# A second layer reordered: the chain of sums on VectorE takes taps 0, 2, 4, and the small operations move between them

## The diff under test

The chain on VectorE takes taps 0, 2 and 4 and starts the sum in the buffer that GpSimd then finishes. Each of its two adds stands right behind its product. GpSimd adds the other six products one after the other, in the order 3, 1, 5, 6, 8, 7, once the chain is done, and each has a buffer of its own. On TensorE the order of spreads and convolution taps is new, the filter matmul opens the even steps, and `turn_split` stands ahead of the last spread. The small operations of VectorE and one of ScalarE are moved.

```diff
-CHAIN = (6, 7, 8)
-NPOOL = 6
+CHAIN = (0, 2, 4)
+POOL_TAPS = (3, 1, 5, 6, 8, 7)
...
-        prod0 = carve(2 * 1024).rearrange("p (n f) -> p n f", n=2)
-        prod = carve((NPOOL - 1) * 1024).rearrange("p (n f) -> p n f", n=NPOOL - 1)
-        sumb = carve(1024)
+        total = carve(2 * 1024).rearrange("p (n f) -> p n f", n=2)
+        prod = {t: carve(1024) for t in POOL_TAPS}
...
TensorE:
             for i in range(NS):
-                for t in range(TAPS):
-                    spread_filter(i, t)
-                    if i >= LAG:
-                        conv_tap(i - LAG, t)
-                    if i % 2 == 0 and i // 2 + 1 < NF:
-                        if t == 0:
-                            filters(i // 2 + 1)
-                        if t == 2:
-                            turn_filters(i // 2 + 1)
-                    if t == TAPS - 1 and i + 1 < NS:
-                        turn_split(i + 1)
+                b, f = i - LAG, i // 2 + 1
+                opens = i % 2 == 0 and f < NF
+                if opens:
+                    filters(f)
+                spread_filter(i, 0)
+                spread_filter(i, 1)
+                conv_taps(b, 0, 1)
+                spread_filter(i, 2)
+                if opens:
+                    turn_filters(f)
+                spread_filter(i, 3)
+                conv_taps(b, 2, 3)
+                spread_filter(i, 4)
+                conv_taps(b, 4)
+                spread_filter(i, 5)
+                conv_taps(b, 5, 6)
+                spread_filter(i, 6)
+                conv_taps(b, 7)
+                spread_filter(i, 7)
+                if i + 1 < NS:
+                    turn_split(i + 1)
+                spread_filter(i, 8)
+                conv_taps(b, 8)
...
ScalarE:
                 if more and not even:
                     filt_split(f)
+                    filt_split_mid(f)
                 if i:
                     leaky(i - 1)
                 if more and even:
                     filt_square(f)
-                if more and not even:
-                    filt_split_mid(f)
...
VectorE:
-                for t in range(TAPS):
-                    tap(i, t)
-                    if more and even:
-                        if t == 4:
-                            square_sum(f)
-                        if t == 6:
-                            filter_reciprocal(f)
-                        if t == 7:
-                            filter_normalise(f)
-                    if more and not even:
-                        if t == 2:
-                            split_residue(f)
-                        if t == 4:
-                            split_last(f)
-                add(i, CHAIN[1])
+                tap(i, 0)
+                if more and not even:
+                    split_residue(f)
+                tap(i, 1)
+                tap(i, 2)
+                add(i, 2)
+                tap(i, 3)
+                tap(i, 4)
+                add(i, 4)
+                tap(i, 5)
+                if more and not even:
+                    split_last(f)
+                if more and even:
+                    square_sum(f)
+                tap(i, 6)
+                if more and even:
+                    filter_reciprocal(f)
+                tap(i, 7)
+                tap(i, 8)
                 if i >= LAG:
                     final(i - LAG)
-                add(i, CHAIN[2])
+                if more and even:
+                    filter_normalise(f)
...
GpSimd:
+            def add_tap(i, k):
+
+                n, a = 256 * rows_of(i), total[:, i % 2, 0:256 * rows_of(i)]
+                t = POOL_TAPS[k]
+                pool.wait_ge(prod_done, TAPS * i + t + 1)
+                if k == 0:
+                    pool.wait_ge(chain_done, 2 * i + 2)
+                else:
+                    pool.wait_ge(pool_done, POOL_STEPS * i + k)
+                pool.tensor_tensor(a, a, prod[t][:, 0:n], ALU.add).then_inc(pool_done, 1)
...
-            for i in range(NS):
-                for o in range(POOL_STEPS):
-                    sum_step(i, o)
+            for i in range(NS + 1):
+                if i:
+                    add_tap(i - 1, 4)
+                    add_tap(i - 1, 5)
+                if i < NS:
+                    for k in range(4):
+                        add_tap(i, k)
```

More of the change, by code:

```diff
@@ L69 @@
 CF_HI, CF_MID, CF_LO = slice(1, 6, 2), slice(2, 5, 2), slice(0, 1)
-CHAIN = (6, 7, 8)
-NPOOL = 6
+CHAIN = (0, 2, 4)
+POOL_TAPS = (3, 1, 5, 6, 8, 7)
 POOL_STEPS = 6
-FREED_AT = {1: 1, 2: 5, 3: 2, 4: 3, 5: 4}
 RSLOTS = 4
@@ L510, in spread_filter @@
                     if tap in CHAIN[1:]:
-                        pe.wait_ge(chain_done, 2 * before + tap - CHAIN[0])
+                        pe.wait_ge(chain_done, 2 * before + CHAIN.index(tap))
                     else:
@@ L535, in conv_tap, with conv_taps @@
                     mm.then_inc(conv_ready, 1)
+            def conv_taps(b, *taps):
+                if b >= 0:
+                    for t in taps:
+                        conv_tap(b, t)
             pe.wait_ge(mlp_in, 16)
@@ L701, in leaky @@
                 n = rows_of(i)
-                summed = prod0[:, i % 2, 0:256 * n].rearrange("p (r w) -> p r w", w=W)
+                summed = total[:, i % 2, 0:256 * n].rearrange("p (r w) -> p r w", w=W)
                 for s in range(2):
@@ L999, in tap @@
                 dve.wait_ge(spread_ready, u + 1)
-                if t == 0 and i >= 2:
+                if t == CHAIN[0] and i >= 2:
                     dve.wait_ge(y_done, i - 1)
[L1002 to L1005, removed]
+                if t in POOL_TAPS and i:
+                    dve.wait_ge(pool_done, POOL_STEPS * (i - 1) + POOL_TAPS.index(t) + 1)
                 spread = spread_ps[u % 2][:, 0:n]
-                dst = prod0[:, i % 2, 0:n] if t == 0 else prod[:, t - 1, 0:n] if t < NPOOL \
-                    else sumb[:, 0:n] if t == CHAIN[0] else spread
+                dst = total[:, i % 2, 0:n] if t == CHAIN[0] else spread if t in CHAIN else prod[t][:, 0:n]
                 dy, dx = t // 3, t % 3
@@ L1019, in add @@
                     dve.wait_ge(chain_done, 2 * i + 1)
-                dve.tensor_tensor(sumb[:, 0:n], spread_ps[u % 2][:, 0:n], sumb[:, 0:n], ALU.add)\
-                   .then_inc(chain_done, 1)
+                a = total[:, i % 2, 0:n]
+                dve.tensor_tensor(a, spread_ps[u % 2][:, 0:n], a, ALU.add).then_inc(chain_done, 1)
             def final(b):
@@ L1238, in band_steps @@
                             tap_argument(n + 1, k)
[L1240 to L1261, removed]
+            def add_tap(i, k):
[3 more added lines that the diff above has]
+                if k == 0:
                     pool.wait_ge(chain_done, 2 * i + 2)
-                    pool.wait_ge(pool_done, done + 5)
-                    pool.tensor_tensor(a, a, sumb[:, 0:n], ALU.add).then_inc(pool_done, 1)
+                else:
+                    pool.wait_ge(pool_done, POOL_STEPS * i + k)
+                pool.tensor_tensor(a, a, prod[t][:, 0:n], ALU.add).then_inc(pool_done, 1)
             pool.memset(ones_row[:, :], 1.0).then_inc(ones_done, 1)
```

## What the kernel has to compute

```python
def _ddf_mul(x, cf, sf):            # x: B, 64, 256, 256; K = 3
    xp = jnp.pad(x, ((0, 0), (0, 0), (PAD, PAD), (PAD, PAD)))
    out = jnp.zeros_like(x)
    for t in range(K * K):
        u, v = (t // K, t % K)
        patch = xp[:, :, u:u + H, v:v + W]
        out = out + patch * cf[:, :, t, None, None] * sf[:, t:t + 1, :, :]
    return out
# _ddfpack:
sf = _filter_norm_spatial(einsum('bchw,kc->bkhw', x, Ws) + bs)      # nine values per pixel
cf = _filter_norm_channel(relu(x.mean(axis=(2, 3)) @ W1.T + b1) @ W2.T + b2, std_ch, C)
# layer 1:
out = _ddfpack(x, Ws, bs, W1, b1, W2, b2, std_ch)
out = jnp.where(out >= 0, out, 0.1 * out)
out = conv3x3(out, Wc) + bc
return x + out
```

## Baseline

| | us |
|---|---|
| median of 3 runs (lowest, highest) | 998.27 (997.21, 998.66) |
| the profiled execution's own time | 997.56 |
| its span on the slowest core (core 7) | 995.7 |
| spans of the eight cores | 989.1 to 995.7 |
| TensorE matmuls busy | 828.8 (83%) |
| VectorE busy | 836.6 (84%) |
| GpSimd busy | 744.7 (75%) |
| ScalarE busy | 433.1 (43%) |

### Profiler output for the unedited kernel

The page is one execution under the profiler, slowest core; times in us unless marked ns, Lnnn a source line. Parts: engine busy times, 40 slices in busy tenths (PEclk is TensorE's granted clock), DMA queues, the critical chain, the costliest instruction groups (busy, mean ns, idle before and its releaser), DMA issues.

```text
span 995.7 us, 18474 instructions; the slowest of 8 cores (989.1 to 995.7 us)
## 1 busy us (share of the span) xinstructions
PE 828.8 (83%) x7234; PEld 397.6 (40%) x7234; DVE 836.6 (84%) x1115; ACT 433.1 (43%) x873; POOL 744.7 (75%) x416
## 2 busy tenths in 40 slices
PE   4787888888778876467989898989898989989896
PEld 4676777777667765121222222222222222222222
DVE  3699888988988887598889989888988898889971
ACT  0667777877777786233232222323232223121210
POOL 2357877877877786298888788878888797888770
PEclk9788888988988899557999999999999999999999
DMA  8423333333331120400122222223231313222212
GB/s 202 154 87 88 96 89 88 97 91 107 118 98 45 45 56 24 95 0 1 43 70 59 64 64 64 65 50 78 46 82 43 83 45 75 53 69 59 64 43 64
DMA packets 36896, 71.31 MB, mean 72 GB/s; under 512 B 4701, under 2 KB 21598, under 8 KB 34890
## 3 DMA queue, kind: packets, MB, share of 16 engines
q1 hardware_dynamic: 36522, 69.87, 26.9%
q10 hardware_dynamic: 288, 0.27, 0.1%
HBM read 36.31 MB, written 16.78 MB: 53 GB/s over the span
## 4 chain that ended last, share of the span: by engine, by line
PE 53%; DVE 34%; issue 8%; ACT 2%; DMA 1%; POOL 1%; SPq 0%; DVEq 0%; POOLq 0%; ACTq 0%
PE bank L531 25%; PE bank L515 13%; DVE bank L1011 6%; PE bank L448 5%; PE bank L392 4%; DVE work L1027 4%; DVE work L1020 4%; DVE work L859 3%; DVE work L837 2%; PE bank L479 2%; DVE work L822 2%; DVE work L868 2%; DMA image<-in_x 1%; DVE work L796 1%; DVE work L1011 1%
## 5 line engine op out<-in xcount | busy, mean ns | idle before, releaser
L1011 DVE TENSOR_TENSOR work<-bank,image 128x1024 f32<-128x1024 f32 (+1 forms) x231 | 276.4, 1205 | 56.0 <-PE bank L515 55.9
L531 PE MATMUL bank<-image,l1c 64*64 64x512 f32 x2304 | 313.0, 618 | 12.5 <-DVE work L1027 12.5
L515 PE MATMUL bank<-work,sel_sf 108*128 108x512 bf16 x585 | 186.4, 401 | 47.4 <-ACT work L694 32.5
L448 PE MATMUL bank<-work 128*64 128x128 f32 (+1 forms) x2304 | 163.5, 295 | 24.5 <-ACT work L629 23.5
L629 ACT ACTIVATE work<-work 128x1024 f32<-128x1024 f32 x128 | 134.5, 1051 | 70.4 <-DVE work L859 68.7
L448 PEld LDWEIGHTS bank<-work 128*64 128x64 f32 x2304 | 136.9, 155 | 39.0 <-ACT work L629 28.9
L515 PEld LDWEIGHTS bank<-work,sel_sf 108*128 108x128 bf16 x585 | 35.5, 98 | 257.3 <-issue 165.1
L694 ACT ACTIVATE work<-bank 108x1024 bf16<-108x1024 bf16 (+1 forms) x33 | 33.4, 1012 | 208.9 <-PE bank L498 208.9
L1264 POOL TENSOR_TENSOR work<-work 128x1024 f32<-128x1024 f32 (+1 forms) x33 | 77.0, 2332 | 56.6 <-DVE work L1020 56.1
L859 DVE TENSOR_TENSOR work<-l0c,bank 128x1024 f32<-128x1024 f32 x83 | 99.3, 1201 | 22.4 <-PE bank L448 21.7
L531 PEld LDWEIGHTS bank<-image,l1c 64*64 64x64 f32 x2304 | 61.8, 132 | 139.2 <-issue 110.8
(11 more groups left out here) (121 smaller groups left out, 1071.0 us busy)
## 6 DMA issues: line engine op xcount, KB each, us to landing
work<-image SPq DMA_DIRECT2D x128, 128.0 KB, 2.4
out<-work SPq DMA_DIRECT2D x64, 256.0 KB, 3.3
image<-in_x SPq DMA_DIRECT2D x14, 1024.0 KB, 5.8
work<-in_xt SPq DMA_DIRECT2D x51, 256.0 KB, 3.5
work<-in_xt SPq DMA_DIRECT2D x17, 288.0 KB, 3.8
image<-in_x SPq DMA_DIRECT2D x4, 256.0 KB, 6.7
work<-in_x SPq DMA_DIRECT2D x1, 1024.0 KB, 7.4
l1c<-in_l_const SPq DMA_DIRECT2D x1, 571.5 KB
```

The costliest lines, as they stand in the source:

```text
L448: mm = pe.matmul(low_ps[m % 2][C * s:C * s + C, out_lo:out_hi], xt_sb[:, NG * q + j, s, :], moving[s][:, lo:hi], start=(j == 0), stop=(j = ...
L515: mm = pe.matmul(spread_ps[u % 2][:, 512 * k:512 * k + 512], sel_sf_sb[:, t, :], sf_st[:, i % 2, 512 * k:512 * k + 512], start=True, stop= ...
L531: mm = pe.matmul(conv_ps[C * h:C * h + C, s, :], wconv_sb[C * s:C * s + C, t, :], E[C * s:C * s + C, r0:r0 + 2, dx:dx + W], start=(t == 0) ...
L1011: dve.tensor_tensor(dst.rearrange("p (r w) -> p r w", w=W), spread.rearrange("p (r w) -> p r w", w=W), E[:, r0:r0 + rows_of(i), dx:dx + W] ...
```

## Measured

Change in run time: -4.9%.

The changed kernel takes 949.34 us (948.05 to 951.21), the kernel before, run beside it, 998.46 us (997.21 to 998.82). The ratio is 0.9512, with an interval of 0.9492 to 0.9531.

The account below looks back on a forecast made before the run. TensorE at 31.0 us was to bound two steps, VectorE near 30; 0.5 us of waits make 31.5, 2.4 less. Over 14.4 pairs 35 us go, the first and last steps give perhaps 1: 963 us, between 954 and 979.

Parts of the forecast that it names:

- The direction and the place: Whole kernel: 0.94 chance of faster, 0.03 same, 0.03 slower; most of the gain in the steady pairs of steps, 35 us.
- the change removes no work: TensorE in the steady part: its matmul work was to stay at about 31.0 us for two steps.
- TensorE's waits at the seam of two steps: Step ends: the early turn hides ScalarE's copy (1.12 us wait), and two spreads run ahead of the final (0.32 us).
- The adds in the middle: Middle of each step: VectorE's adds move there from the end, where TensorE ran ahead of them or behind.
- the last add ahead of its second spread: Step end in the kernel before: TensorE was said to wait for this add before its second spread; no size given.
- The waits of 1.12 and 0.32 us: Step end in the kernel before: TensorE waits 1.12 us for ScalarE's filter copy and 0.32 us for the final.
- VectorE's floor: VectorE in two steps: needs near 30 us, lower than its busy time and below TensorE's 31.0.
- 0.15 us extra: VectorE's adds: each of four in two steps depends on the operation just before it and costs some 0.15 us more.
- 31.5 were forecast: Steady part: two steps take 31.5 us, 2.4 less than before, with TensorE at 31.0 plus about 0.5 of waits.
- the two ends: First and last steps of the kernel: they give perhaps 1 us.
- The waits of TensorE: New order, two steps: short waits for the final in the odd step and for product 1, about 0.5 us in all.
- GpSimd's late end: Even steps: late leaky ReLU and square make VectorE wait before tap 7, some 3 us a pair, 1005 us; slower: 0.03.

## Review

### Why the prediction was wrong

The direction and the place were right, the size was not: 35 us forecast, 49 measured (998.46 to 949.34 us).

**The main cause.** The prediction said that the change removes no work and so kept TensorE at 31.0 us for two steps. That step failed. TensorE's work for two steps fell from 31.07 to 29.28 us, with the same matmuls, because the new loop puts matmuls of one kind side by side. In the kernel before, bf16 spreads (108 rows by 128 columns) and f32 convolution taps (64 by 64 tiles) alternate, and a spread with its tap takes 1.56 us. In the changed kernel's trace a spread with another 128-column matmul right behind it takes 0.44 us (700.15 to 700.59 us). A tap in a row of taps takes 0.85 us (the second of two) to 0.88 (nine in a row at the end, 7.96 us). So each change to taps and back costs 1.56 - 0.44 - 0.88 = 0.24 to 0.27 us. The new loop makes six such rounds a step and not nine: 0.7 to 0.8 us a step, 1.4 to 1.6 of the 1.79 us for two. With the taps ungrouped again, and all else as changed, TensorE's work went back to 30.8 us, two steps took 32.08 us in place of 30.76, and the kernel 968.8 us in place of 949.3: 20 us. The other runs whose granted clock was 1.00 in the steady part agree. Where the taps stand alone the work for two steps is 30.8 to 31.1 us (the kernel before, and the three runs with the taps ungrouped, with the old loop whole, and with the old loop and an early turn of the split). Where they are grouped it is 29.3 to 29.7 us (the changed kernel, and the two runs with the turn of the split late and with the small operations at their old taps). The Trainium skill, TensorEngine Tiling (Array Packing), section Tiling Modes, says that changing the tiling mode drains the engine. The 0.24 to 0.27 us a round agree with such a cost, though no run here parts the change of tile from the change of type, or from the weight load of the spread, which begins only as the taps before it end (at 703.43 us for the spread at 703.44).

**What the rest of the gain is.** It comes from TensorE's waits at the seam of two steps, and it was forecast: they were 2.86 us in two steps before and are 1.48 after. Undone one after the other, beginning from the changed kernel, by the ratios to the kernel before: ungrouping the taps costs 20 us (0.9512 to 0.9715), moving the filter matmul back behind the first tap 15 us more (to 0.9865), moving the turn of the split back to the end 11 us more (to 0.9978). The 15 and the 11 are uncertain by about 5 us, the interval of the run between them, and they hold about 0.3 us of TensorE's work in two steps (30.8 against 31.1) beside the waits. Only 2 us are left for the new order of VectorE, GpSimd and ScalarE by itself. The sizes depend on the order of undoing: with everything else new, the late turn of the split costs 6 us and not 11 (955.4 us), since TensorE has 1.5 us of slack in two steps.

**The adds in the middle** were forecast as a gain, and they are, but only as the condition for the new TensorE loop. The same loop on the old VectorE order, with both adds at the end of the step, took 1050.4 us, 5.4% slower than the kernel before. The two spreads that then open a step wait for those adds, 0.77 and 1.64 us in an even step, 2.13 and 1.22 in an odd one, and the clock falls to 0.91 in the stretch. In two steps the longer waits cost 2.9 us and the matmuls at the lower clock 2.5, and the grouping takes back 1.8. The prediction also had TensorE wait, in the kernel before, for the last add ahead of its second spread. That wait is 0.1 us: the spread begins 1.13 us behind its tap (771.96 and 773.09 us) where 1.03 is usual. The waits of 1.12 and 0.32 us that it named, twice, are 2.88 us and so all of the 2.86.

**VectorE's floor** was put near 30 us for two steps and came out at 29.76 us. An add that reads the product just before it was priced 0.15 us extra, from two adds in a row that take 2.54 us where two products take 2.34, which is 0.20. In the changed kernel such an add starts 1.26 us behind that product (704.33 and 705.59 us) where the next product would start after 1.13 (703.20 and 704.33), so 0.13. As TensorE's work is less than VectorE's now, VectorE for the most part sets the pace: it is busy 96.8% of the steady part, and two steps take 30.76 us where 31.5 were forecast. The difference of 0.74 us in 14.5 pairs is 11 of the 14 us that were missed. Of the rest, 1.7 us lie between the times (49.1 us less) and the spans of the slowest cores (995.7 and 948.3, 47.4 less), and what is left is the two ends, which gave 0.6 us, and rounding.

**The waits of TensorE** were put at 0.5 us for two steps, for the final in the odd step and for product 1. Both are there, 0.58 and 0.51 us, and a third of 0.42 for a product ahead of the odd step's second spread: 1.5 us in all. So the forecast was 1.7 us too high in the work and 1.0 too low in the waits, and the smaller error hid a part of the larger one. In the run with the taps ungrouped, where the work is 30.8 us, near the 31.0 of the prediction, the waits were 1.3 us (32.08 - 30.8) and the kernel took 968.8 us. That the forecast of 963 lies no further from the result is in part luck.

**GpSimd's late end**, the way to a slower kernel, did not come: VectorE waits 0.33 us for ScalarE's square in each even step, not 3 us. The square sum stands late enough behind tap 5. Put one tap earlier, with the other small operations at their old taps too, the wait is 1.73 us and the kernel takes 970.8 us. So the danger was real and the margin is about one product.

**What limits the kernel now** is, for the most part, VectorE, which still waits 0.43 us for a spread and 0.33 us for ScalarE in two steps. This, and that GpSimd at 92% has no part in it, is read from the traces and was not tried.

### What to carry to other kernels

The work of TensorE is not the sum of its matmuls: count the changes between kinds of matmul (tile shape, type), price one round from a place in the trace where each kind runs alone, and group what the buffers allow. Where two engines are both about nine tenths busy, an order on one of them may pay only with the order on the other that fits it. Here the new order without the new TensorE loop gave 2 us, the new TensorE loop without the rest cost 54, and together they gave 49. Put work that waits for nobody at the head of a step, where the engine would wait for the other one anyway.

### What the runs showed of the hardware

A round from bf16 spreads to 64 by 64 f32 taps and back cost TensorE 0.24 to 0.27 us beyond the two kinds run by themselves, although the columns streamed are the same.

An add on VectorE (128x1024, f32) that reads the result of the operation just before it started 1.26 us behind it, and an operation that doesn't 1.13 us.

In the run with the new TensorE loop alone, TensorE waited 2.13 us, ran one spread and waited 1.22 us more. The spread between the two waits already ran at about half speed (1.01 us for what takes 0.60), and so did the matmuls behind them (3.65 us for what takes 1.95). The granted clock of that run was 0.91 over 400 us; that is, part of the time at the lower level of 1.2 GHz instead of 2.4. Waits of 0.77 and 1.64 us with one spread between them, in the same run, left the matmuls behind at their full speed (0.61 us), and waits of up to 1.2 us in the steady part of the other runs left the granted clock at 1.00.
